# One core, five-stage transformer kernel: the transposes of a head pair in the bank of its mix, logits three steps later, each mix in two halves

## The diff under test

The pair transposes leave the ring of three banks. They now write bank 7, in which the pair was mixed, and ScalarE's second copy reads it there; the first mix of the next pair waits for that copy. The mixes of a period of eight steps go to steps 6, 7, 9 and 10 after the first logits, the transposes to step 11. Logits run three steps later against the scores (`LAG`). In a step the order on TensorE becomes: score tile of component 0, logits, first half of the mix (256 of the 512 queries), score tile of component 1 and any other tile, second half of the mix, pair transposes. `ao` has two buffers in place of four. `LAG + PAIR_AT` is unchanged, so the number of steps is, too.

```diff
--- before.py
+++ after.py
@@ -884,9 +884,9 @@
 NG = HEADS // GH
 UNITS = HEADS * Q
 GSTEPS = GH * Q
-LAG = GSTEPS + 7
+LAG = GSTEPS + 10
 RING = 16
-PAIR_AT, SQUARES, OT_AT, PROJ_AT = 14, 12, 19, 22
+MIX_AT, PAIR_AT, SQUARES, OT_AT, PROJ_AT = (6, 7, 9, 10), 11, 12, 19, 22
 SLOTS_C1, LAG_C1 = 4, 3
 
 
@@ -1077,7 +1077,7 @@
         mparts = ph.sb("mparts", [P, 2, Q, 2, SPLIT, GH], BF16)
         mT = ph.sb("mT", [2 * SPLIT * GH, 2, S], BF16)
         pT = ph.sb("pT", [P, RING, S])
-        ao = ph.sb("ao", [P, 4, S])
+        ao = ph.sb("ao", [P, 2, S])
         ot = ph.sb("ot", [P, Q, HEADS, 2, 32])
         rr = ph.sb("rr", [P, Q * HEADS, 2])
         oh = ph.sb("oh", [P, Q * HEADS, HV])
...
@@ -1115,9 +1115,6 @@
             out = [("score", s // UNITS, 2 * (s % UNITS) + half) for half in range(2) if s < units]
             if group_at(s) is not None:
                 out += [("maxima", group_at(s), 0)]
-            p = (s - LAG - PAIR_AT) // (2 * Q)
-            if 0 <= p < pairs and s == pair_tile_step(p):
-                out += [("pair", p, 0)]
             for n in range(run):
                 if s == last_pair[n] + OT_AT:
                     out += [("oT", n, 0), ("oT", n, 1)]
@@ -1125,14 +1122,16 @@
                     out += [("proj", n, 0), ("proj", n, 1)]
             return out
 
-        order = [t[0] for s in range(steps) for t in tiles(s)]
-        pair_counts = [sum(k == "pair" for k in order[:i + 1]) for i in range(len(order))]
-
-        def tiles_until(step):
+        def done_until(step):
             return sum(len(tiles(s)) for s in range(step + 1))
 
-        def done_until(step):
-            return sum(t[0] != "pair" for s in range(step + 1) for t in tiles(s))
+        def pair_at(s):
+            p = (s - LAG - PAIR_AT) // (2 * Q)
+            return p if 0 <= p < pairs and s == pair_tile_step(p) else None
+
+        def mix_at(s):
+            p, r = divmod(s - LAG - MIX_AT[0], 2 * Q)
+            return Q * p + MIX_AT.index(r + MIX_AT[0]) if 0 <= p < pairs and r + MIX_AT[0] in MIX_AT else None
 
         def unit(u):
 
@@ -1192,10 +1191,7 @@
                     nonlocal made
                     bank, slot = made % 3, n % 2
                     if made >= 3:
-                        if order[made - 3] == "pair":
-                            pe.wait_ge(pair_done.sem, pair_counts[made - 3])
-                        else:
-                            pe.wait_ge(tile_done.sem, made - 2 - pair_counts[made - 3])
+                        pe.wait_ge(tile_done.sem, made - 2)
                     if kind == "score":
                         k, half = k // 2, k % 2
                         head, m = k // Q, k % Q
@@ -1216,10 +1212,6 @@
                             last = nc.tensor.transpose(psb[0:2 * SPLIT * GH, m * P:(m + 1) * P],
                                                        mparts[:, n % 2, m, :, :, :].rearrange("p a b c -> p (a b c)"),
                                                        identb[:, :])
-                    elif kind == "pair":
-                        pe.wait_ge(mixed_read.sem, n + 1)
-                        for q in range(Q):
-                            last = nc.tensor.transpose(ps[:, bank, q * P:(q + 1) * P], ao[:, n % 4, q * P:(q + 1) * P], ident[:, :])
                     elif kind == "oT":
                         pe.wait_ge(scaled.sem, 2 * (n + 1))
                         oq = oh[:, :, :].rearrange("p (q h) e -> p q (h e)", q=Q)
@@ -1249,32 +1241,46 @@
                                                 qs[rows, n % 2, head, :], start=True, stop=True)
                     logit_made(last)
 
-                def mix(w):
-
-                    m = w % Q
-                    pe.wait_ge(prob_made.sem, 2 * w + 2)
-                    if m == 0 and w >= Q:
-                        pe.wait_ge(mixed_read.sem, w // Q)
-                    if 2 * w % UNITS == 0:
-                        pe.wait_ge(v_ready.sem, 2 * w // UNITS + 1)
+                def mix(w, cols):
+
+                    m, first = w % Q, cols == 0
+                    if first:
+                        pe.wait_ge(prob_made.sem, 2 * w + 2)
+                        if m == 0 and w >= Q:
+                            pe.wait_ge(pair_done.sem, w // Q)
+                        if 2 * w % UNITS == 0:
+                            pe.wait_ge(v_ready.sem, 2 * w // UNITS + 1)
+                    part = slice(S // 2 * cols, S // 2 * (cols + 1))
                     for i in range(4):
                         n, head, _ = unit(2 * w + i // 2)
-                        last = nc.tensor.matmul(ps[32 * i:32 * i + 32, 7, :], v1[:, n % 2, m, head, :],
-                                                pT[:, (4 * w + i) % RING, :], start=m == 0, stop=m == Q - 1,
-                                                skip_group_check=True)
-                    mixed(last)
+
+                        last = nc.tensor.matmul(ps[32 * i:32 * i + 32, 7, part], v1[:, n % 2, m, head, :],
+                                                pT[:, (4 * w + i) % RING, part], start=m == 0 and first,
+                                                stop=m == Q - 1 and not first, skip_group_check=True)
+                    if not first:
+                        mixed(last)
+
+                def pair(p):
+                    pe.wait_ge(mixed_read.sem, p + 1)
+                    for q in range(Q):
+                        last = nc.tensor.transpose(ps[:, 7, q * P:(q + 1) * P], ao[:, p % 2, q * P:(q + 1) * P], ident[:, :])
+                    turned(last)
 
                 for s in range(steps):
 
-                    for t in tiles(s)[:2]:
+                    u, w = s - LAG, mix_at(s)
+                    for t in tiles(s)[:1]:
                         tile(*t)
-                    u = s - LAG
                     if 0 <= u < units:
                         logits(u)
-                    for t in tiles(s)[2:]:
+                    if w is not None:
+                        mix(w, 0)
+                    for t in tiles(s)[1:]:
                         tile(*t)
-                    if u >= 4 and (u - 4) % 2 == 0 and (u - 4) // 2 < units // 2:
-                        mix((u - 4) // 2)
+                    if w is not None:
+                        mix(w, 1)
+                    if pair_at(s) is not None:
+                        pair(pair_at(s))
 
             @block.scalar
             def _(act):
@@ -1295,21 +1301,18 @@
                         if t >= RING:
                             act.wait_ge(mixed.sem, (t - RING) // 4 + 1)
                         prob_made(nc.scalar.activation(pT[:, t % RING:t % RING + 2, :], ps[:, bank:bank + 2, :], ACT.Exp, scale=HD ** -0.5))
-                    for t in tiles(s - 1) if s else []:
-                        if t[0] == "pair":
-                            p = t[1]
-                            at = tiles_until(s - 2) + [k[0] for k in tiles(s - 1)].index("pair")
-                            act.wait_ge(tile_made.sem, at + 1)
-                            n, h = p // (HEADS // 2), 2 * (p % (HEADS // 2))
-                            if n and h == 0:
-                                act.wait_ge(sums_read.sem, 2 * n)
-                            pair_done(nc.scalar.copy(
-                                ot[:, :, h:h + 2, :, :].rearrange("p q h c e -> p q (h c e)"),
-                                ps[:, at % 3, :].rearrange("p (q r) -> p q r", q=Q)))
-                    if u >= 10 and (u - 10) % 8 == 0 and (u - 10) // 8 < pairs:
-                        p = (u - 10) // 8
-                        act.wait_ge(mixed.sem, Q * (p + 1))
-                        mixed_read(nc.scalar.copy(ao[:, p % 4, :], ps[:, 7, :]))
+                    w, p = mix_at(s), pair_at(s)
+                    if w is not None and w % Q == Q - 1:
+                        act.wait_ge(mixed.sem, w + 1)
+                        mixed_read(nc.scalar.copy(ao[:, w // Q % 2, :], ps[:, 7, :]))
+                    if p is not None:
+                        act.wait_ge(turned.sem, p + 1)
+                        n, h = p // (HEADS // 2), 2 * (p % (HEADS // 2))
+                        if n and h == 0:
+                            act.wait_ge(sums_read.sem, 2 * n)
+                        pair_done(nc.scalar.copy(
+                            ot[:, :, h:h + 2, :, :].rearrange("p q h c e -> p q (h c e)"),
+                            ps[:, 7, :].rearrange("p (q r) -> p q r", q=Q)))
                     if s == LAG + 1:
                         act.wait_ge(lam_step.sem, 2)
                         lam_exp(nc.scalar.activation(le[:, :], le[:, :], ACT.Exp))
@@ -1326,8 +1329,6 @@
                     nonlocal made
                     bank = made % 3
                     made += 1
-                    if kind == "pair":
-                        return
                     dve.wait_ge(tile_made.sem, made)
                     if kind == "score":
                         k, half = k // 2, k % 2
```

(4 more changed lines are left out.)

## The program it belongs to

```python
q = q.reshape(B, N, H, 2, HD); k = k.reshape(B, N, H, 2, HD)
v = v.reshape(B, N, H, 2 * HD)

def sdpa(qi, ki):
    s = jnp.einsum('bnhd,bmhd->bhnm', qi, ki) * scale
    p = jax.nn.softmax(s, axis=-1)
    return jnp.einsum('bhnm,bmhe->bhne', p, v)
a1 = sdpa(q[:, :, :, 0], k[:, :, :, 0])
a2 = sdpa(q[:, :, :, 1], k[:, :, :, 1])
o = a1 - lam * a2
...
return o @ w_proj.T + b_proj
```

## The kernel as it stood

| | |
|---|---|
| time, median of 3 runs | 7250.43 us (7244.36 to 7258.05) |
| the profiled execution: time, span | 7258.62 us, 7257.0 us |
| mean granted TensorE clock, whole span | 0.896 |
| stage of the change, in the trace | from about 1863 us to 3895 us |
| busy from 2400 to 2800 us, of 400 us | PE 311.75, DVE 285.41, ACT 238.87 us |

### Its profile

One profiled execution on the slowest core, in us unless ns is written; L12 is line 12 of the kernel. 1 busy time (PEld: TensorE's weight loads), 2 busy tenths in 40 slices (PEclk: granted clock), 3 DMA queues, 4 the chain that ended last, 5 costly groups with the idle time before them and its releaser, 6 DMA issues. The chain is left out here.

```text
span 7257.0 us, 71631 instructions
## 1 busy us (share of the span) xinstructions
PE 5812.1 (80%) x24900; PEld 2952.0 (41%) x24900; DVE 3813.1 (53%) x8244; ACT 2709.7 (37%) x3560; POOL 1033.8 (14%) x720
## 2 busy tenths in 40 slices
PE   5876887777677777777876989599979968698998
PEld 3544453234112111121213444356645644355567
DVE  5776774124677767676773323255445547422221
ACT  3443443125365656565663323132223314111100
POOL 2232322024011010101010111000000000211112
PEclk8888888989788888898898999799989989899999
DMA  0000003666332232323211111000000003222245
GB/s 22 19 13 13 19 19 103 194 196 207 75 35 37 31 41 26 44 28 42 30 25 54 66 54 64 34 12 18 9 15 12 12 24 121 81 85 69 81 118 139
DMA packets 369001, 415.12 MB, mean 57 GB/s; under 512 B 25696, under 2 KB 342880, under 8 KB 368480
## 3 DMA queue, kind: packets, MB, share of 16 engines
q1 hardware_dynamic: 360608, 392.58, 22.0%
q0 software_dynamic: 6144, 16.79, 0.8%
q10 hardware_dynamic: 1920, 1.57, 0.1%
HBM read 289.75 MB, written 119.54 MB: 56 GB/s over the span
## 5 line engine op out<-in xcount | busy, mean ns | idle before, releaser
L1336 DVE TENSOR_REDUCE c1b_mx<-c1b_psum 128x1 f32<-128x512 f32 x2048 | 1282.8, 684 | 480.2 <-PE c1b_psum L1208 479.5
L1297 ACT ACTIVATE c1b_pT<-c1b_psum 128x1024 f32<-128x1024 f32 x1024 | 1029.1, 1025 | 729.1 <-PE c1b_psum L1248 693.0
L1208 PE MATMUL c1b_psum<-c1b_ks,c1b_qs 48*128 48x512 bf16 x2048 | 613.3, 426 | 366.8 <-ACT c1b_ot L1306 198.1
L1208 PEld LDWEIGHTS c1b_psum<-c1b_ks,c1b_qs 48*128 48x128 bf16 x2048 | 140.8, 96 | 1209.8 <-DVE c1b_mx L1336 738.7
L1262 PE MATMUL c1b_psum<-c1b_pT,c1b_v 128*32 128x512 f32 x4096 | 627.9, 683 | 0.7 <-ACT c1b_ao L1312 0.6
L1248 PE MATMUL c1b_psum<-c1b_qs,c1b_ks 51*128 51x512 bf16 x2048 | 527.4, 419 | 104.0 <-DMA c1b_qs<-c1b_mT 101.0
L2491 PE MATMUL d_psum<-d_xT,d_w 128*128 128x512 f32 x1024 | 446.2, 596 | 1.8 <-DVE d_xT L2510 1.8
L622 POOL TENSOR_TENSOR a_gm<-a_gm,a_t 128x512 f32<-128x512 f32 x240 | 323.6, 1348 | 156.9 <-DVE a_t L610 130.2
L610 DVE SCALAR_TENSOR_TENSOR a_t<-a_ex,a_bdt,a_psum 128x128 f32<-128x128 f32 x1024 | 278.7, 343 | 91.0 <-PE a_psum L588 41.8
L2518 ACT ACTIVATE d_gate<-d_psum 128x512 f32<-128x512 f32 x128 | 76.4, 597 | 628.6 <-PE d_psum L2491 628.6
L2491 PEld LDWEIGHTS d_psum<-d_xT,d_w 128*128 128x128 f32 x1024 | 196.0, 192 | 242.9 <-issue 242.2
(11 more groups left out here) (396 smaller groups left out, 9689.0 us busy)
## 6 DMA issues: line engine op xcount, KB each, us to landing
b_w<-in_w SPq DMA_DIRECT2D x64, 1024.0 KB, 10.3
scratch_qk_parts<-c1a_parts SPq DMA_DIRECT2D x64, 384.0 KB, 2.6
c_x<-scratch_x SPq DMA_DIRECT2D x48, 512.0 KB, 4.0
d_w<-in_w SPq DMA_DIRECT2D x48, 512.0 KB, 6.2
c1b_qs<-scratch_qk_parts SPq DMA_DIRECT2D x180, 128.0 KB
c1b_ks<-scratch_qk_parts SPq DMA_DIRECT2D x180, 128.0 KB
c_w<-in_w SPq DMA_DIRECT2D x16, 1024.0 KB, 8.0
scratch_x<-c_x SPq DMA_DIRECT2D x32, 512.0 KB, 2.9
```

The lines of the kernel that those rows point to most:

```text
L1208: last = nc.tensor.matmul(ps[:, bank, :], qs[rows, slot, head, m * P:(m + 1) * P], ks[rows, slot, head, :], start=True, stop=True)
L1297: prob_made(nc.scalar.activation(pT[:, t % RING:t % RING + 2, :], ps[:, bank:bank + 2, :], ACT.Exp, scale=HD ** -0.5))
L1336: tile_done(nc.vector.tensor_reduce(mx[:, g % 2, m, head % GH, half:half + 1], ps[:, bank, :], AX.X, ALU.max, negate=True))
```

## Timing with the edit

Change in run time: -2.9%.

The changed kernel takes 7041.99 us (median of 4 runs, 7032.42 to 7052.77) against 7249.27 us before (median of 4 runs): ratio 0.9713, 95% interval 0.9696 to 0.9731, so 207 us or 2.9% faster.

What follows compares the result with a forecast made beforehand. No engine was taken as full: VectorE, with most unavoidable work, was busy 285 of 400 us, and TensorE and VectorE held each other up. 173 + 50 + 64 + 20 - 90, about 217 us less, gave 7033 us, between 6940 and 7160.

Steps and rivals of the forecast that it cites:

- The pair tile in the ring: Pair tile holds one of three banks until ScalarE copies it; moving it saves 1.35 us a pair, 173 us.
- Halves keep VectorE fed: Mix steps: a score between two halves of a mix removes most VectorE idling, about 0.4 us a pair, 50 us gained.
- The price of the halves: Mix steps: parted scores and sixteen short products for eight add 0.3 us TensorE time per mix, costing about 90 us.
- The DMA of the maxima: Logits wait 6 us each sequence for this DMA; three more steps cover about 4 us, 64 us gained over 16.
- The clock: TensorE's granted clock, mean 0.85 where the change acts: fewer stops should keep it up, returning perhaps 20 us.
- The warning: Split makes TensorE the limit at both levels, 0.7 us more per mix, 358 us: about 7320 us; chance of slower 0.09.

## Afterwards

### Why the sum came out right, though two of its five terms had the wrong size and one the wrong sign

**The cause.** The kernel became 207 us faster (7249 to 7042) because in the attention stage TensorE no longer stands still for the copy of each pair of heads, stands still for half as long for the maxima's DMA, and is granted the full clock for longer. The pair's transposes in bank 7, the bank of its own mix, and the logits three steps later, without the halves, brought 259 us (7250 to 6992 us). The halves between the scores gave 50 us of that back. The waits for the pair's copy, 198 us in the stage, are gone; those for the maxima's DMA fell from 101 to 50 us; the granted clock rose from 0.87 to 0.94 in the 1600 us from 2000 to 3600.

**The pair tile in the ring, forecast 173 us.** The step said that the pair's transposes keep one of the three banks of the ring until ScalarE has copied them, and that VectorE runs dry behind that. The mechanism was right. The 1.35 us a pair took the usual 0.22 us of idle time off twice where one time was due: 0.22 us is what VectorE idles in two steps, and by the same rows it is 1.57 us. The size depends on what else stops TensorE: bank 7 alone gave 96 us at the old lag, and 217 us when the lag was already longer (7208 to 6992 us). At the full clock a pair of heads took 12.50 us from transposes to transposes before and 11.06 us with bank 7, the longer lag and scores side by side. Pairs that also hold the work on the maxima, every second one, went from 13.3 to 12.1 us. The mean of both, 1.3 us over 128 pairs, is about 170 us, close to the forecast. With the old lag the low clock took much of that away again, as far as the traces tell: it stayed at 0.87 though the stops were gone. In all these kernels the mixes also stand at new steps; that move was not measured apart.

**Halves keep VectorE fed, forecast 50 us gained.** The step said that a score between two halves of a mix gives VectorE work where it idles behind a whole mix, 0.22 us in two steps. In this change it failed, in its sign: parting the scores made TensorE slower by more than that. With the two scores side by side again and the halves behind them the kernel took 6987 us, 55 us less than the change, and VectorE waited for scores 84.7 us of 1000 and not 117.9 us. It was not wrong everywhere. Put alone on the kernel before, where a mix comes only every second step, the halves took a pair without work on the maxima from 12.50 to 12.17 us at the full clock, near the 0.4 us of the forecast; the one pair with that work that ran wholly at the full clock took 14.01 us for 13.3 us. The change sets mixes into neighbouring steps, and there no kind of pair gained.

**The price of the halves, forecast 90 us from parted scores and short products.** The step said that the two scores no longer run side by side and that sixteen short products replace eight. Two reasons were named and only one is real. Sixteen short products last exactly as long as eight long ones (1.07 us in both). The parted scores cost it all: a mix step went from 1.54 to 1.99 us at the full clock and from 2.83 to 3.52 us at the low one. The forecast had 0.3 us and hid it behind VectorE at the full clock. But with mixes in neighbouring steps TensorE has no pause there at the full clock either: the pair of heads took 11.55 us with the scores parted against 11.06 us, and 12.4 against 12.1 us where it holds the maxima. That makes some 50 us over 128 pairs; 55 were measured. Together the two terms on the halves said 40 us lost, and 50 to 55 were. So they were near the truth as a net sum and wrong as reasons.

**How the two scores lost each other.** One component's operands lie on partitions 0 to 47, the other's from 64 on. Issued one behind the other the two products start together and both end in 0.39 us; each of them apart shows as one product of 0.39 us. The Trainium skill says why in "TensorE: Matmul & The Clock Gate", Part 3: Packing small matmuls: products in different tiles of the array run at the same time, and the span of a pack is that of one product and a few ns for each further tile. The trace agrees, 0.39 us for two as for one.

**The DMA of the maxima, forecast 64 us.** The step said that the logits wait for this DMA once a sequence, 6 us each time, and that three more steps cover 4 us of it. Right in kind: the stop fell from 101 to 50 us in the change. Its effect was under-sized. The longer lag gave 42 us alone, where the pair's stops stayed at 196 us, but 163 us on top of bank 7, 54 us from shorter stops and most of the rest, as far as the traces tell, from the clock. With whole mixes and eight steps more instead of three the stop vanished and the kernel took 6953 us.

**The clock, forecast 20 us gained.** Too small. Time at the lower level fell from 404 to 189 us of 1600. At the low level mix steps take 2.83 us for 1.54, so this is worth up to about half of the 215 us, some 100 us. What is left of the gain after the pairs' 122 us and the DMA's 51 us is about 50 us. The clock's part lies somewhere between the two; it was not measured by itself. The Trainium skill says in "TensorE: Matmul & The Clock Gate", Part 1, that "the default state is throttled, and activity releases the throttle." The trace agrees in so far as each of the 14 low stretches of the kernel after begins at a stop for the DMA. The length of a stop alone does not tell when the clock falls: with the transposes in bank 7 and the old lag there were 66 low stretches, 36 of them of 3 us or less, and 38 of the 66 began with no stop longer than 0.6 us near them, such as one that begins at 2848 us after TensorE had made no mix from 2842.5 to 2847.2 us. What exactly starts those stays open.

**The warning.** The way to a slower kernel was that the halves make TensorE the limit at both levels, 0.7 us more for each mix. Put on the kernel before by themselves they did cost 269 us, but mostly by another way: at the full clock one kind of pair became shorter (12.17 us for 12.50 us) and the other longer (14.01 us for 13.3 us, one pair), an estimated 25 us in all, while the time at the low level, where a mix step takes 3.52 us with halves and 2.83 us without, doubled to 837 of 1600 us. The change is faster because the other two parts outweigh the halves.

The forecast of 7033 us is 9 us off the measured 7042 by luck, since the errors offset each other: too much for VectorE's idle time (50 us gained where the part lost) against too little for lag and clock.

### What to carry to other kernels

Count the readers of a ring of banks: one tile that another engine reads late stops all that follow it, so give it a bank that waits anyway, such as the one its data came from. Keep products that share the array by rows next to each other in program order; a piece of other work between them cost more here than the smoother supply brought. A wait removed and one shortened are worth more together than the sum of both alone (259 us against 96 and 42), and TensorE's clock rose to 0.94 only when both were done (0.87 and 0.89 in the stage with one alone, 0.87 before); so try such parts in combination before dropping one for a small gain.

### What the runs showed of the hardware that was not expected

- Cutting an fp32 product in four column tiles from eight instructions of 512 columns into sixteen of 256 changed nothing: 1.07 us either way, step 1.54 us either way.
- More work for TensorE did not hold its clock up. With the halves alone it was busy 87% of the stretch from 2000 to 3600 us and was granted 0.73; the kernel before was busy 77% (1239.92 of 1600 us) and had 0.87. The same work keeps TensorE busy nearly twice as long at the low level (a whole mix 1.94 us for 1.07 us), so here a high share of busy time did not go with a high clock.
- With bank 7 at the old lag the clock fell 66 times in 1600 us, 36 times for 3 us or less, with no stop of TensorE longer than 2.21 us outside the 14 waits for the DMA in that stretch.
- A kernel can lose little at the full clock and much as a whole. With the halves alone pairs of heads at the full clock were 0.33 us shorter or 0.7 us longer than before, by turns, and the kernel was 269 us slower, while TensorE stood at the low level for 837 us of 1600 instead of 404.
